# One decoder layer on eight cores: residual sums on TensorE, the key bias as a 97th row, and new orders of engines and transfers

### What does this kernel compute?

```python
def fp4_quant_dequant(x):                       # blocks of 16
    scale = jnp.maximum(jnp.max(jnp.abs(xb), -1, keepdims=True) / 6.0, 1e-12)
    return _GRID[jnp.searchsorted(_MID, jnp.abs(xb / scale))] * jnp.sign(xb / scale) * scale

# self-attention
att = softmax(where(causal, (x @ Wq) @ (x @ Wk).T / 16, -inf))
a = layer_norm(att @ v + v, gamma, beta) @ Wfc + bfc
x = _layernorm(x + a)
# cross-attention
attn = softmax(clip(q @ k.T * 0.25, -10000, 10000))        # q = x Wq + bq, k = ctx Wk + bk, v = ctx Wv + bv
attn = where(any(isnan(attn)), 1 / 375, attn)
x = _layernorm(x + (attn @ v) @ Wo + bo)
# feed-forward
h = silu(fp4(x) @ fp4(w_gate).T) * (fp4(x) @ fp4(w_up).T)
x = _layernorm(x + fp4(h) @ fp4(w_down).T)
```

### What was edited?

The residual inputs are multiplied by an identity on TensorE into the PSUM bank in which the projection then accumulates; for the first two sums the identity has a 113th row of ones, and the bias lies in a 113th row of the input. The key bias is a 97th row of the second key weight half, against a row of ones in the context, so that the high part and the rest of a sequence's keys are one instruction each on ACT and DVE. Waits for quantized weights and for exponentials are finer, the transfers have a new order, and so have the lists of all engines; beyond what is shown, the orders of the attention stage on PE, ACT and DVE, and of the weight pieces on GpSimd, are changed too.

```diff
+        ident_row = sb("ident_row", [N + 1, N])
...
-        xwkv = sb("xwkv", [CK, 2, 2, D])
-        xwk, xwv = xwkv[:, 0], xwkv[:, 1]
-        columns = sb("columns", [128, 4 * DK])
-        bkT, bvT, gammaT, betaT = (columns[:, i * DK:(i + 1) * DK] for i in range(4))
-        rows = sb("rows", [N, 2, D])
-        bfc_b, bo_b = rows[:, 0, :], rows[:, 1, :]
+        xwkv = sb("xwkv", [CK + 1, 2, 2, D])
+        xwk, xwv = xwkv[:, 0], xwkv[0:CK, 1]
+        columns = sb("columns", [128, 3 * DK])
+        bvT, gammaT, betaT = (columns[:, i * DK:(i + 1) * DK] for i in range(3))
         bq_row = sb("bq_row", [1, D])
-        xT, x_nat = sb("xT", [128, DK, T]), sb("x_nat", [N, NB, D])
-        cT_both = sb("cT", [CK, NB, 2, NK])
-        cT = [cT_both[:, b] for b in range(NB)]
+        xT, x_nat = sb("xT", [128, DK, T]), sb("x_nat", [N + 1, NB, D])
+        cT_both = sb("cT", [CK + 1, NB, 2, NK])
...
-            def stack_keys(b, *parts):
-                for part in parts:
+            def stack_keys(b, *slots):
+                for slot in slots:
+                    part = KEY_PARTS[slot]
                     if part == 0:
-                        sp.wait_ge(keys_hi, DK * (b + 1))
+                        sp.wait_ge(keys_hi, b + 1)
                     else:
                         sp.wait_ge((keys_mid, keys_low)[part - 1], (1, DK)[part - 1] * (b + 1))
-                    for slot in range(SLOTS):
-                        if KEY_PARTS[slot] == part:
-                            sp.dma_start(kst[b][slot:ROWS:SLOTS], kparts_all[b][:, part]).then_inc(keys_stacked[b], 16)
-
+                    sp.dma_start(kst[b][slot:ROWS:SLOTS], kparts_all[b][:, part]).then_inc(keys_stacked[b], 16)
+
+            sp.dma_start(xT[:], xT_in).then_inc(qk_in, 16)
             sp.dma_start(wqk[:], Wqk).then_inc(qk_in, 16)
-            sp.dma_start(xT[:], xT_in).then_inc(qk_in, 16)
+            sp.dma_start(wv[:], Wv).then_inc(v_in, 16)
+            sp.dma_start(cT_both[0:CK], ctxT_in).then_inc(ctx_in, 16)
+            sp.dma_start(xwkv[0:CK], xWkv).then_inc(keys_in, 16)
+            sp.dma_start(xwk[CK:, 1, :], bk_in).then_inc(keys_in, 16)
+            sp.dma_start(x_nat[0:N], x_own).then_inc(x_in, 16)
+            sp.dma_start(x_nat[N:], bfc_in).then_inc(x_in, 16)
             sp.dma_start(raw[0][:], w_gate).then_inc(ffn_in[0], 16)
-            sp.dma_start(wv[:], Wv).then_inc(v_in, 16)
-            sp.dma_start(columns[:], columns_in).then_inc(keys_in, 16)
-            sp.dma_start(cT_both[:], ctxT_in).then_inc(ctx_in, 16)
-            sp.dma_start(xwkv[:], xWkv).then_inc(keys_in, 16)
-            sp.dma_start(rows[:].rearrange("p r d -> p (r d)"), rows_in.partition_broadcast(N)).then_inc(x_in, 16)
-            sp.dma_start(x_nat[:], x_own).then_inc(x_in, 16)
+            sp.dma_start(columns[:], columns_in).then_inc(columns_read, 16)
+            sp.dma_start(bq_row[:], bq_in).then_inc(bq_read, 16)
             sp.dma_start(wfc[:], Wfc).then_inc(late_in, 16)
+            sp.dma_start(raw[1][:], w_up).then_inc(ffn_in[1], 16)
             sp.dma_start(xwq[:], xWq).then_inc(cross_in, 16)
-            sp.dma_start(bq_row[:], bq_in).then_inc(bq_read, 16)
-            load_scan(0)
-            sp.dma_start(raw[1][:], w_up).then_inc(ffn_in[1], 16)
-            stack_keys(0, 0)
             sp.dma_start(raw[2][:], w_down).then_inc(ffn_in[2], 16)
-            stack_keys(0, 1)
-            stack_keys(0, 2)
             load_scan(1)
-            stack_keys(1, 0)
-            load_scan(2)
-            stack_keys(1, 1)
+            stack_keys(0, 0, 1, 3, 2, 5, 4)
+            load_scan(3, 0)
+            stack_keys(1, 0, 1, 3, 2, 5, 4)
+            sp.dma_start(x1_bo[N:], bo_in).then_inc(bo_read, 16)
+            load_scan(4, 2, 10, 6, 5, 7, 8, 9)
             sp.dma_start(xwo[:], xWo).then_inc(out_in, 16)
-            stack_keys(1, 2)
-            load_scan(3, 4, 9, 5, 6, 7, 8, 10)
...
-                        last = mm(bank[4 + 2 * b + m][:, 0:NK], xwk[:, k, m * 128:(m + 1) * 128], cT[b][:, k, :], start=k == 0, stop=k == 1)
+                        rows = CK + k
+                        last = mm(key_bank(b, m), xwk[0:rows, k, m * 128:(m + 1) * 128], cT_both[0:rows, b, k, :], start=k == 0, stop=k == 1)
...
+            def residual_x1(b):
+                if b == 0:
+                    pe.wait_ge(consts, 1)
+                    pe.wait_ge(x_in, 32)
+                    pe.wait_ge(v_ok, 1)
+                    pe.wait_ge(pT_ok, NB)
+                else:
+                    pe.wait_ge(pT_ok, 1)
+                mm(bank[2 + b][0:N, 0:D], ident_row[:], x_nat[:, b, :], stop=False)
+
+            def residual_x2(b):
+                if b == 0:
+                    pe.wait_ge(bo_read, 16)
+                pe.wait_ge(aT_cp, b + 1)
+                mm(bank[a_bank[b]][0:N, D:2 * D], ident_row[:], x1_bo[:, b, :], stop=False)
+
+            def residual_y(b):
+                if b == 0:
+                    pe.wait_ge(w_kept, 6)
+                    pe.wait_ge(xqT_ok, 1)
+                else:
+                    pe.wait_ge(x2_ok, NB)
+                    pe.wait_ge(hidden_ok, 2)
+                mm(bank[down_bank[b]][0:N, D:2 * D], ident[0:N, 0:N], x2[:, b, :], stop=False)
...
-                pe.wait_ge(w_quant, CUTS * (w + 1))
+                pe.wait_ge(w_quant, CUTS * w + n + 2)
...
-                if p > 1:
-                    pe.wait_ge(exp_ok, 2 * (p - 1))
                 for j in range(2):
+                    if p > 1:
+                        pe.wait_ge(exp_ok, 2 * p - 3 + j)
                     last = mm(score_bank(2 * p + j)[0:N, 0:NKF], qst[b][:, first + j, :], kst[b][:, first + j, :])
...
             self_projection(1)
             self_values(0)
+            self_values(1)
             self_scores()
-            self_values(1)
             keep_warm(2, bank[7])
             keys(0, 0)
             turn_self(0)
@@ -597,6 +629,8 @@
             keep_warm(1, bank[7])
             self_heads(0)
             self_heads(1)
+            residual_x1(0)
+            residual_x1(1)
             keys(0, 1)
             keys(1, 0)
             keep_warm(2, bank[7])
@@ -606,99 +640,100 @@
             keep_warm(1, bank[7])
             project_hs(0)
             project_hs(1)
+            keys(1, 1)
             means()
-            keys(1, 1)
             turn_x1(0)
             queries(0)
             values(0, 0)
             keep_warm(2, bank[2])
...
-            def keys_high(b, m):
-                act.wait_ge(keys_ps, DK * b + m + 1)
-                nc.scalar.activation(kparts[b][:, 0, m], bank[4 + 2 * b + m][:, 0:NK], ACT.Identity, bias=bkT[:, m:m + 1]).then_inc(keys_hi, 1)
+            def keys_high(b):
+                act.wait_ge(keys_ps, DK * (b + 1))
+                copy(kparts[b][:, 0], both_keys(b)).then_inc(keys_hi, 1)
...
+            self_keys()
             self_query()
-            self_keys()
+            self_values_out()
             self_weights(0)
             self_weights(1)
-            self_values_out()
             self_turned(0)
             self_turned(1)
-            magnitude(0, 0)
-            magnitude(0, 1)
-            keys_high(0, 0)
-            keys_high(0, 1)
+            keys_high(0)
             hs_turned(0, 0)
             hs_turned(0, 1)
             hs_turned(1, 0)
             hs_turned(1, 1)
             keys_middle(0)
-            keys_high(1, 0)
+            keys_high(1)
             x1_turned(0)
-            keys_high(1, 1)
+            keys_middle(1)
             queries_high(0)
...
-            def keys_left(b, m):
-                dve.wait_ge(keys_hi, DK * b + m + 1)
-                nc.vector.scalar_tensor_tensor(out=krest[b][:, m], in0=bank[4 + 2 * b + m][:, 0:NK], scalar=bkT[:, m:m + 1],
-                                               in1=kparts[b][:, 0, m], op0=ALU.add, op1=ALU.subtract).then_inc(keys_rest, 1)
-
+            def keys_left(b):
+                dve.wait_ge(keys_hi, b + 1)
...
-            def x1_sum(b):
-                at = bank[2 + b][0:N, 0:D]
-                dve.wait_ge(bfc_ok, b + 1)
-                dve.wait_ge(fc_ps, b + 1)
-                nc.vector.tensor_tensor(at, at, x1s[:, b, :], ALU.add).then_inc(x1sum_ok, 1)
-
             def x1_statistics(b):
-                statistics(bank[2 + b][0:N, 0:D], st_x, b, x1sum_ok, x1stat_ok)
+                statistics(bank[2 + b][0:N, 0:D], st_x, b, fc_ps, x1stat_ok)
 
...
-            scales_of(0, 0)
-            scales_of(0, 1)
-            scales_of(0, 2)
-            scales_of(0, 3)
             self_masked()
             self_maxima()
             context_sum(0)
@@ -1251,123 +1266,121 @@
             self_inverses()
             hs_sum(0)
             hs_statistics(0)
+            hs_sum(1)
             hs_moments(0)
-            hs_sum(1)
             hs_statistics(1)
             hs_moments(1)
-            keys_left(0, 0)
+            scales_of(0, 0)
             hs_normed(0)
             hs_normed(1)
```

(166 more changed lines are left out.)

255 lines of the change are left out of this document (122 added, 133 removed).

### What did one profiled run look like?

The page is one execution under the profiler, slowest core; times in us unless marked ns, Lnnn a source line. Parts: engine busy times, 40 slices in busy tenths (PEclk is TensorE's granted clock), DMA queues, the critical chain, the costliest instruction groups (busy, mean ns, idle before and its releaser), DMA issues.

```text
span 116.2 us, 1963 instructions; the slowest of 8 cores (110.2 to 116.2 us)
## 1 busy us (share of the span) xinstructions
PE 98.0 (84%) x657; PEld 65.6 (56%) x657; DVE 82.8 (71%) x176; ACT 64.4 (55%) x143; POOL 72.2 (62%) x111
## 2 busy tenths in 40 slices
PE   4994799993999978799999898869786999989930
PEld 2483454662555565685867567657554655566610
DVE  1009829379962599999798999895950599997651
ACT  4011444801273949899698899976775165443100
POOL 6998825827896999930099999994964201322220
PEclk9999999998555899999999999999999999999995
DMA  3999899996389958000689500000000000000002
GB/s 116 250 259 246 167 277 314 226 254 166 77 220 238 282 135 318 1 3 15 176 285 358 234 0 0 0 6 0 0 0 0 6 0 3 0 0 0 0 0 79
DMA packets 5499, 13.69 MB, mean 118 GB/s; under 512 B 753, under 2 KB 2642, under 8 KB 5490
## 3 DMA queue, kind: packets, MB, share of 16 engines
q1 hardware_dynamic: 5490, 13.58, 41.9%
HBM read 11.04 MB, written 0.23 MB: 97 GB/s over the span
## 4 chain that ended last, share of the span: by engine, by line
PE 44%; DMA 18%; DVE 12%; ACT 9%; SPq 6%; issue 5%; POOL 3%; POOLq 1%
PE ps L300 34%; DMA raw<-in_w_up 14%; PE ps L303 10%; DMA scan<-in_scan 5%; ACT soft L824 3%; ACT prob L742 2%; ACT L969 1%; POOL kparts L1496 1%; DVE ps L1135 1%; DVE vs L1048 1%; DVE qslots L1121 1%; DVE qslots L1125 1%; DVE st L1039 1%; SPq L274 1%; DVE kparts L1020 1%
## 5 line engine op out<-in xcount | busy, mean ns | idle before, releaser
L824 ACT ACTIVATE soft<-ps,shift 112x376 f32<-112x376 f32 x32 | 16.5, 587 | 2.2 <-DVE shift L1142 2.0
L1149 DVE TENSOR_SCALAR clipped<-soft 112x375 f32<-112x375 f32 x32 | 17.5, 588 | 0.0
L1135 DVE TENSOR_REDUCE ps<-ps 112x2 f32<-112x750 f32 x16 | 14.7, 938 | 1.7 <-PE ps L300 1.7
L303 PE MATMUL ps<-ident,clipped 112*125 112x112 f32 x96 | 14.3, 277 | 1.4 <-ACT prob L742 0.8
L1496 POOL TENSOR_TENSOR wt<-raw,wsc 128x352 f32<-128x352 f32 x12 | 9.3, 795 | 8.9 <-DVE wsc L1034 8.8
L303 PEld LDWEIGHTS ps<-ident,clipped 112*125 112x125 f32 x96 | 12.8, 188 | 3.5 <-ACT prob L742 2.2
L742 ACT COPY prob<-ps 125x336 f32<-125x336 f32 x32 | 13.0, 449 | 2.7 <-PE ps L303 2.6
L300 PE MATMUL ps<-warm 128*128 128x512 bf16 x37 | 12.9, 454 | 1.5 <-DVE warm L1242 1.5
L1026 DVE TENSOR_REDUCE wsc<-raw 128x88 f32<-128x1408 f32 x3 | 4.8, 1614 | 9.9 <-DMA raw<-in_w_gate 7.4
L1496 POOL TENSOR_TENSOR raw<-wt,wsc 128x352 f32<-128x352 f32 x12 | 9.4, 796 | 0.2
L300 PE MATMUL ps<-kst,qst 97*112 97x376 bf16 x32 | 7.7, 331 | 1.9 <-ACT soft L824 1.1
(11 more groups left out here) (160 smaller groups left out, 230.5 us busy)
## 6 DMA issues: line engine op xcount, KB each, us to landing
scan<-in_scan SPq DMA_DIRECT2D x8, 500.5 KB, 5.8
kst<-kparts SPq DMA_DIRECT2D x12, 188.0 KB, 5.3
kparts<-in_scan SPq DMA_DIRECT2D x2, 500.5 KB, 5.4
raw<-in_w_gate SPq DMA_DIRECT2D x1, 704.0 KB, 7.1
raw<-in_w_up SPq DMA_DIRECT2D x1, 704.0 KB, 15.8
raw<-in_w_down SPq DMA_DIRECT2D x1, 704.0 KB, 7.9
cT<-in_ctxT SPq DMA_DIRECT2D x1, 562.5 KB, 9.8
wqk<-in_Wqk SPq DMA_DIRECT2D x1, 512.0 KB, 3.6
```

Of the source, the lines that this page charges most:

```text
L303: return nc.tensor.transpose(o, i, idt)
L824: nc.scalar.activation(soft_of(g), score_bank(g)[0:N, 0:NKF], ACT.Exp, bias=shift[:, g:g + 1]).then_inc(exp_ok, 1)
L1135: nc.vector.tensor_reduce(pair[:, :, NKF], pair[:, :, 0:NK], X, ALU.max, negate=True).then_inc(sx_max, 1)
L1149: nc.vector.tensor_scalar(clipped_of(g), soft_of(g)[:, 0:NK].rearrange("q (c k) -> q c k", k=KP), 1.0, soft_of(g)[:, NK:NKF], ALU.min, ALU ...
```

### How fast was the old version?

| what | value |
|---|---|
| median of 3 runs (lowest to highest) | 122.86 us (117.4 to 123.79) |
| profiled execution, its own time | 118.0 us |
| its span on the slowest core (core 7) | 116.2 us |
| spans of the eight cores, 0 to 7 | 113.0, 113.4, 111.7, 111.9, 113.7, 110.2, 111.9, 116.2 us |
| mean granted clock of core 7, of core 6 | 0.945, 0.998 |
| busy on core 7: PE, DVE, POOL, ACT | 84%, 71%, 62%, 55% |
| first wait of TensorE for wv | PEld 1.9 us, PE 1.6 us |
| wait of DVE for w_gate, ahead of `scales_of(0, 0)` | 7.4 us |
| wait of DVE for w_up, ahead of `scales_of(1, 0)` | 2.4 us |

### What did the forecast say?

It took the slowest core as bound by the w_up transfer up to the heads, then PE at 90% and DVE at 92%. Terms 3 + 1 + 1.3 = 5.3 us off 118.0 gave about 113 us, range 109.5 to 118.

### Did it help?

New time over old: 0.943, so faster.

The changed kernel took 116.34 us, the median of 4 runs (110.19 to 125.91), against 120.13 us (117.0 to 123.79) for the kernel before. The comparison gives a ratio of 0.943 (95% interval 0.930 to 0.956): 110.2 and 110.8 us against 117.0 and 117.4 us.

A forecast was written before the change was run, and what follows sets the result against it.

The forecast's parts named there:

- counted nothing in the heads: The 42 us of the heads: PE at 90% and DVE at 92% keep their work, so no gain was counted.
- the earlier transfer of w_up: Before the heads: w_up queued ahead of about 950 KB puts x1 4 us earlier, of which 3 us are kept.
- a shorter gap keeps the clock up: Core 7, 8 us at clock 0.50: a gap shorter by 2 to 3 us may prevent it, 1 us.
- the sums: Three residual sums on the chain, 0.43 + 0.44 + 0.44 us, become matmuls run before the projection: 1.3 us.
- The other side: Heads: late down weights or keys behind w_down, a core still at half clock: 120.5 us; slower by over 2%, 0.07.

The follow-up runs named there:

- second profile: The changed kernel run again with no edit and profiled; that run took 112.63 us, ratio 0.957 against the kernel before.

### Why was the prediction right in its range and wrong in its reasons?

**The time.** 113 us (109.5 to 118) was forecast, from 118.0. The runs without a core near a clock of 0.82 took 110.2 and 110.8 us, the median of all four was 116.34. Both lie in the range, and the kernel is faster, but of the four places where the forecast put or denied a gain, only one was sized well. That the sum came near is luck: 4 of its 5.3 us were for two steps that did not bring what they were counted for, and the 4.3 us that a median core won lie in a stretch for which nothing was counted, apart from the residual sums.

**Main cause of the measured gain: the first three quarters of the heads run faster, under the new lists of all engines together.** The forecast counted nothing in the heads, since TensorE and VectorE were about 90% busy there and the change was held to take no work away. In fact the start of the heads, VectorE's first maximum of scores, did not move (36.0 us on the median core in both kernels), and everything behind it got 4.3 us shorter (73.7 to 69.4 us). By the end of the 24th of the 32 exponentials 3.2 of these were won (28.3 to 25.1 us); up to the last exponential 1.7 were lost again, and 2.0 were won from there to the last clip and 0.7 behind it (medians over the cores, which need not add up). In the first of these stretches TensorE's idle time fell from 2.9 to 1.1 us on the median core, and VectorE's busy time from 26.4 to 24.0, so the change did take work from there.

No single part accounts for the 3.2 us. With the transfers, the residual sums or the last quarter of the heads put back as before, the 24th exponential still ended at 25.1, 25.1 and 25.4 us; with the new last quarter, w_down's scales moved ahead, or both given to the kernel before, it ended at 28.5, 28.3 and 28.4. What is left is the order of the earlier heads on TensorE, ScalarE and VectorE, the order of the weight pieces on GpSimd, and the finer waits for exponentials and weights; these were not taken apart, and which of them does it stays open. The order is easily spoiled: with two of the four steps in which VectorE works out the scales of w_down, 1.9 us, put behind the first clip of the changed kernel, all the 3.2 us were gone (28.6 us).

**The end of the heads.** With the last quarter of the heads put back into the old order, the changed kernel took 2.6 us more behind the first maximum (72.0 us): VectorE then waits 1.0 us (1.4 us in the kernel before) for the first sequence's projection with two clips of the second sequence behind it, and 4.8 us pass from the last exponential to the last clip instead of 2.9. But this is not a share of the gain that can be added to others: the same new order given to the kernel before won 2.4 us behind the last exponential, lost 1.8 ahead of it, and left the time as it was (ratio 0.999).

**Step that failed: the earlier transfer of w_up brings the heads 3 us forward.** w_up did land 3.9 us earlier on the median core (18.1 instead of 22.0 us). But in the kernel before VectorE waited for it on three of the eight cores only, by 0.6 to 2.6 us; the forecast had taken the slowest core for all. x1 came at 24.5 instead of 26.6 us, half of the 4 us forecast, and nothing of it reached the heads. VectorE worked through from 18 to 36 us, with the scales of all three weights. It is not the only limit there: taking 1.9 us of scales out of this stretch moved the first maximum by 0.5 us, and VectorE then waited 1.26 us for ScalarE (core 0). The new queue is still needed: with the old one in the changed kernel the first maximum came 2.7 us later. What it gains the new lists spend. The Trainium skill, "DMA: Bandwidth & Descriptors", section on queues, rings and completion order, says that a DMA engine consumes the descriptors of a ring in order. The trace agrees: w_gate, w_up, xwq and w_down, issued in this order, landed in it on core 0 of the changed kernel (at 15.4, 17.9, 18.5 and 20.4 us). With less queued ahead of it, w_up needed 10.8 us from issue to landing on core 7 instead of 15.8:

```profile
raw<-in_w_up SPq DMA_DIRECT2D x1, 704.0 KB, 15.8
raw<-in_w_up SPq DMA_DIRECT2D x1, 704.0 KB, 10.8
```

**Step that failed: a shorter gap keeps the clock up, 1 us.** The gap did get shorter, 0.52 us instead of 2.26, and the changed kernel fell to half clock as well: two cores of one profile made their first maximum at 39.2 us, against 35.1 us on three cores at full clock. Such a core makes a run longer: 110.2 and 110.8 us with no core at a mean clock below 0.96, 112.6 and 113.2 us with one or two in a later set of runs. It is not the only thing that does, as one more run without such a core took 112.2 us. The profiled run of the kernel before had one (core 7), which may be why its two best runs are 6.7 us longer than those of the changed kernel, and not 4.3 us as on a median core. How often it happens was not settled.

**Step that held: the sums, 1.3 us.** With the sums of x1, x2 and y back on VectorE, the stretch behind the first maximum took 70.5 instead of 69.4 us. That is x2 and y, for which 0.9 us was counted; it is part of the 2.7 us won behind the last exponential. The third, x1's, did not show: it lies ahead of the first maximum, which the other steps hold.

**The other side.** That the keys would be stacked too late behind w_down, or GpSimd be too late with the down weights, did not show: in the chain of waits of the slowest core of the changed kernel (second profile) stands no transfer, and GpSimd has about 1% of it.

### What carries over to other kernels?

A share of 90% busy does not mean that a stretch cannot get shorter: here three quarters of the heads took 3.2 us less, with 1.8 us less idle time of TensorE and 2.4 us less work for VectorE. Cut such a stretch into quarters and compare each before naming the one that matters. Look also at how a pipeline drains: find the waits of each engine between the last instruction of the longest series and the next stage, and move the first sequence's serial chain so that the second's last steps fill its waits. A wait taken away on one engine is worth only what the next-busiest engine on that stretch leaves, and a wait on the slowest core need not be one on the others; measure the moment at which the next stage starts, not the moment at which the data lands. And test a reordering by undoing it in the new kernel and by doing it alone in the old one: here the two answers were 2.6 and 0.5 us.

### What did the runs show of the hardware?

A core can fall to half clock with TensorE hardly idle: from 18 us to the fall the longest idle time listed was 0.52 us, and the stretch at 0.50 lasted about 8 us and cost 4.1 us at the first maximum. Four other cores of the same run, with the same idle times, stayed at 1.00. After a starved stretch of 2.2 us the clock was 0.57 for 4 us, and 1.9 us of VectorE work placed there cost 3.5 us. The stretch at 0.50 is the lower of the two levels, 1.2 and 2.4 GHz, and 0.57 is a mix of both. The Trainium skill, "TensorE: Matmul & The Clock Gate", part 1, has the same two levels and lets idle time throttle the engine. The starved stretch agrees with that; ahead of the other fall no such idle time is seen, and there the measurement decides.
